# Two-layer block: routing from the logits, one exp/log table, and GpSimd making two gating products

### Which function is being tuned?

```python
# layer 0, mixer: 16 heads of 8, chunks of 16 tokens, a carried state
def step(carry, xs):
    W_in, W_out = carry
    k_h = softmax(einsum('blhd,bDhd->blhD', k_t, W_in)) * lr_t[..., 1:]
    q_h = softmax(einsum('blhd,bDhd->blhD', q_t, W_in))
    o_t = q_h @ W_out + (q_h k_h^T * mask) @ v_t
    W_out = W_out + einsum('bnhD,bnhd->bDhd', k_h, v_t)
    for _ in range(2):
        g_out, g_in = -attn(W_in, k_t, v_t), -attn(W_out, v_t, k_t)
        W_in, W_out = W_in - lr_in * g_in, W_out - lr_out * g_out
    return (W_in, W_out), o_t
# layer 0, experts: 8, top 2, weights normalised over the two
gates, indices = top_k(softmax(x @ W_router.T), 2)
gates = gates / sum(gates)
y_e = (silu(x @ wg.T) * (x @ wu.T)) @ wd          # weighted sum over the two experts
# layer 1, mixer: state space scan, 256 channels, 16 states
h = silu(conv(xp) + conv_b); delta = softplus(dlt @ dt_proj_w + dt_proj_b)
state = exp(delta * A) * state + delta * h * B;  y = sum(state * C) + h * D
# layer 1, experts: top 2 of 8 with a capacity of 640 rows per expert
slot = where(mask & (rank <= C), rank - 1, C)
```

### What does the change do?

Routing finds the two experts from the logits themselves by maxima and comparisons over all 32 row tiles at once, in place of a softmax and a maximum and an index search per tile; the two weights come from one exponential of the gap. In layer 1 the test for capacity is folded into the slot. ScalarE loads one named table that holds exponential and logarithm. In the first stage several waits and issue orders move: V is loaded in three parts, the expert table follows the slots, the reciprocal of the first norm follows the convolutions, the gate projection uses seven PSUM banks, and TensorE's waits for the expert weights move to step 3. In the recurrence GpSimd makes the gating products of tiles 0 and 1, ScalarE copies two `up` products to SBUF, and the order of GpSimd, TensorE and ScalarE changes. In front of layer 1's scan ScalarE applies Silu with the bias straight from PSUM, the residual's Silu moves into the first row, and the rank product and the projections change places.

```diff
 # dispatch (VectorE); best = first, second, gap, pick
-                o.link(dve.tensor_reduce(lmx[:], lg, AX_X, ALU.max))
-                tt(lg, lg, bc(lmx[:], 2, E), ALU.subtract).then_inc(logits_ready, 1)
+                def one_hot(j, src, top):
+                    o.link(tt(eq, src, bc(top, 2, E), ALU.is_equal))
+                    o.link(tt(eq, eq, bc(down_e[:], 1, NT), ALU.mult))
+                    o.link(dve.tensor_reduce(pick, eq, AX_X, ALU.max))
+                    o.link(tt(oh[:, j], bc(down_e[:], 1, NT), bc(pick, 2, E), ALU.is_equal))
+                o.link(dve.tensor_reduce(first, lg, AX_X, ALU.max))
+                one_hot(0, lg, first)
+                o.link(dve.scalar_tensor_tensor(others, oh[:, 0], LOWEST, lg, ALU.mult, ALU.add))
+                o.link(dve.tensor_reduce(second, others, AX_X, ALU.max))
+                tt(gap, second, first, ALU.subtract).then_inc(logits_ready, 1)
+                one_hot(1, others, second)
+                tt(mask, oh[:, 0], oh[:, 1], ALU.add).then_inc(mask_ready, 1)
                 dve.wait_ge(probs_ready, layer + 1)
-                o.link(dve.tensor_reduce(lmx[:], lg, AX_X, ALU.add))
-                o.link(dve.reciprocal(lmx[:], lmx[:]))
-                o.link(tt(lg, lg, bc(lmx[:], 2, E), ALU.mult))
-                for i in range(NT):
-                    o.mark(dve.max(top[:, i, :], lg[:, i, :]))
-                o.wait()
-                for i in range(NT):
-                    o.mark(dve.max_index(topi[:, i, :], top[:, i, :], lg[:, i, :]))
...
+                o.link(dve.tensor_scalar_add(wsum[:], gap, 1.0))
+                o.link(dve.reciprocal(w12[:, 0, :], wsum[:]))
+                o.mark(tt(w12[:, 1, :], gap, w12[:, 0, :], ALU.mult))
                 if layer == 0:
-                    unit_length_root(0)
+                    o.mark(dve.tensor_copy(xn_weight, w12[:, 0, :]))
...
-                    o.link(dve.tensor_scalar(keep, rank, float(CAP), None, ALU.is_le))
+                    o.mark(dve.tensor_scalar(keep, rank, float(CAP), float(SKIP), ALU.is_gt, ALU.mult))
                     o.link(tt(rank, rank, bc(tl[:, 2, :], 1, NT), ALU.add))
+                    o.link(tt(rank, rank, keep, ALU.add))
...
             convolve(range(2 * B, NCU))
...
+            unit_length_root(0)
+            o.wait()
             unit_length(0, K)

 # TensorE, first stage and step
-            norms(0, sq_k, 6)
+            norms(0, sq_k, 6, range(1))
             ranks(0)
+            norms(0, sq_k, 6, range(1, 4))
...
-                since(pe, gate_copied, b - 3)
-                pe.matmul(ps[:, 2 + b % 4, :], ...).then_inc(gate_ps, 1)
-            pe.wait_ge(slots_ready, 1)
-            pe.wait_ge(we_loaded, 16 * 3)
+                since(pe, gate_copied, b - 6)
+                pe.matmul(ps[:, gate_bank(b), :], ...).then_inc(gate_ps, 1)
...
                 q_sums(c, 4, HD)
+                if after and not here:
+                    o_sums(c)
                 for k in range(2):
...
-                    if k == 0:
+                    if k == 0 and not here and not after:
                         o_sums(c)
+                if here:
+                    o_sums(c)
             with pe.Fori(0, FIRST - 1) as c:
                 step(c, False)
+            pe.wait_ge(slots_ready, 2)
+            pe.wait_ge(we_loaded, 16 * 3)

 # GpSimd, recurrence
             def q_product(c):
-                pool.wait_ge(p3_ready, c)
+                pool.wait_ge(sum_begins, 2 * c + 1)
                 pool.wait_ge(q_ps, c)
...
+            def gated(c, k):
+                pool.wait_ge(gate_silu, (c - FIRST) * TPS + k + 1)
+                pool.wait_ge(up_copied, (c - FIRST) * (TPS - 1) + k + 1)
+                if k:
+                    pool.wait_ge(qh_ready, c + 1)
+                else:
+                    pool.wait_ge(sum_begins, 2 * c + 2)
+                pool.tensor_tensor(hid[:, k, :], th[:, k, :], ups[:, k, :], ALU.mult).then_inc(hid_pool, 1)
             for c in range(FIRST, NCH - 1):
+                q_product(c)
+                if FIRST < c <= AFTER:
+                    y_scatter(c - 1, 1)
                 if c < AFTER:
-                    gated_first(c)
+                    gated(c, 0)
                 if FIRST < c <= AFTER:
-                    y_scatter(c - 1, TPS - 1)
+                    y_scatter(c - 1, 2)
+                if c < AFTER:
+                    gated(c, 1)
+                    y_scatter(c, 0)
                 o_product(c)
-                q_product(c + 1)
-                if c < AFTER:
-                    for k in range(TPS - 1):
-                        y_scatter(c, k)

 # ScalarE, step
-                if not start:
-                    o_copy(c - 1)
                 if before:
                     y(c - 1, 1)
                 if here:
                     xT(c, 2)
+                if not start:
+                    o_copy(c - 1)
...
                 if here:
+                    up_copy(c, 1)
                     act.preload_act_table(ACT.Silu)
                     silu_gate(c, 0)
...
-                    act.preload_act_table(ACT.Exp)
+                    act.preload_act_table_set(EXP_AND_LOG)

 # VectorE, step
                 q_softmax()
-                gated(1)
...
-                gated(2)
+                gated_last()

 # in front of layer 1's rows: ScalarE, then TensorE
-            taps1(0, 0, 0)
+            act.preload_act_table(ACT.Silu)
+            for g in range(GD):
+                act.wait_ge(inp_ps, g + 1)
+                act.activation(h1[0][:, g, :], ps[:, in_bank(0, g), :], ACT.Silu, bias=conv_b1[:, g:g + 1]).then_inc(h1_ready, 1)
+            act.preload_act_table_set(EXP_AND_LOG)
...
             inner(0, 1)
-            pe.wait_ge(conv1_done, 2)
+            low_rank(0, 0)
+            ranks(1)
             inner(0, 2)
-            inner(0, 3)
-            pe.wait_ge(res_ready, 2)
-            low_rank(0, 0)
             pe.wait_ge(xd_copied, 1)
             delta(0, 0)
             delta(0, 1)
-            ranks(1)
+            inner(0, 3)
```

More of the change, by code:

```diff
@@ L8 @@
 I32 = mybir.dt.int32
-U32 = mybir.dt.uint32
 ALU = mybir.AluOpType
@@ L38 @@
 EPS = 1e-5
+LOWEST = -3.0e38
+EXP_AND_LOG = "natural_log_exp_and_others"
 SKIP = 1 << 20
@@ L548, in op_of, with heads_load @@
             return eng.tensor_tensor(OP, bc(EQ, 2, HD), CS.rearrange("p (D e) l -> p D e l", D=DI)[:, :, :, 1:CH + 1], ALU.mult)
[L550 to L556, removed]
+        def heads_load(eng, lo, hi, w, dst, done):
+            for b in range(lo, hi):
+                eng.wait_ge(stored[b], 16 * ((1, 0, 2).index(w) + 1))
+            eng.dma_start(dst[lo * H:hi * H, :, :],
+                          qkv_scr[w, lo:hi].rearrange("b (h e) t -> (b h) e t", h=H)).then_inc(done, 16)
         block = ctx.enter_context(nc.Block())
@@ L910, in project, with norms @@
                 pe.matmul(ps[:, 2 + cu % 4, :], wproj[:, w * P:(w + 1) * P], xnT[:, b * L:(b + 1) * L], start=True, stop=True).then_inc(proj_ps, 1)
[L912 to L917, removed]
+            def norms(n, sq, bank, pairs):
+                for k in pairs:
+                    pe.wait_ge(squared, 4 * n + k + 1)
+                    for e in (2 * k, 2 * k + 1):
+                        m = pe.matmul(ps[:, bank, :], ident[:], sq[:, e, :], start=(e == 0), stop=(e == HD - 1))
+                if k == 3:
+                    m.then_inc(norm2, 1)
             turn0(0)
@@ L1318, in _ @@
             silu(2 * B - 1)
-            act.preload_act_table(ACT.Exp)
+            act.wait_ge(k_in, 32)
+            for k in range(2):
+                square(K, sq_k, 2 * k)
+            act.preload_act_table_set(EXP_AND_LOG)
             act.wait_ge(logits_ready, 1)
-            act.activation(route[0].lg, route[0].lg, ACT.Exp).then_inc(probs_ready, 1)
-            act.wait_ge(k_in, 32)
-            for k in range(4):
+            act.activation(best[:, 2, :], best[:, 2, :], ACT.Exp).then_inc(probs_ready, 1)
+            for k in range(2, 4):
                 square(K, sq_k, 2 * k)
@@ L1332, in _, with gate @@
                 lr_copy(b)
[L1333 to L1341, removed]
+            for k in range(4):
+                silu(2 * B + k)
+                tap(2 * B + 4 + k)
+            act.wait_ge(q_in, 32)
+            for k in range(4):
+                square(Q, sq_q, 2 * k)
+                silu(2 * B + 4 + k)
             act.preload_act_table(ACT.Sqrt)
             norm_roots(1, 7)
-            act.preload_act_table(ACT.Exp)
+            def gate(b):
+                act.wait_ge(gate_ps, b + 1)
+                act.activation(gateT[:, b * L:(b + 1) * L], ps[:, gate_bank(b), :], ACT.Copy).then_inc(gate_copied, 1)
+            act.preload_act_table_set(EXP_AND_LOG)
+            act.wait_ge(lr_stored, 16)
+            for b in range(3):
+                gate(b)
             act.wait_ge(lr_in, 1)
@@ L1349, in _ @@
             act.activation(LR[:], LR[:], ACT.Ln, bias=1.0).then_inc(lr_log, 1)
```

(36 more changed lines are left out.)

134 lines of the change are left out of this document (68 added, 66 removed).

### What did one profiled run look like?

The page is one execution under the profiler, slowest core; times in us unless marked ns, Lnnn a source line. Parts: engine busy times, 40 slices in busy tenths (PEclk is TensorE's granted clock), DMA queues, the critical chain, the costliest instruction groups (busy, mean ns, idle before and its releaser), DMA issues. The chain is left out here.

```text
span 1330.5 us, 15940 instructions
## 1 busy us (share of the span) xinstructions
PE 1002.1 (75%) x3654; PEld 580.4 (44%) x3655; DVE 1224.0 (92%) x2277; ACT 718.4 (54%) x1364; POOL 701.5 (53%) x637
## 2 busy tenths in 40 slices
PE   3865347878878887787577576668899889898874
PEld 2522335555555555555445532233444444444431
DVE  7998799999999999999997779989999899989999
ACT  5654015555555555555334565457667666766741
POOL 5038732333333333333210017789789778878885
PEclk9687558889889889999877598789999899999988
DMA  9749141000000000000162124455445444543346
GB/s 304 217 115 310 58 134 41 21 20 22 21 24 18 24 16 21 24 18 18 52 204 64 32 103 129 143 141 176 159 152 182 162 140 172 163 156 139 137 150 191
DMA packets 106772, 145.49 MB, mean 109 GB/s; under 512 B 26348, under 2 KB 82425, under 8 KB 101857
## 3 DMA queue, kind: packets, MB, share of 16 engines
q1 hardware_dynamic: 90816, 114.51, 27.2%
q0 software_dynamic: 10240, 25.32, 5.9%
q10 hardware_dynamic: 5664, 5.11, 1.2%
HBM read 112.26 MB, written 39.04 MB: 114 GB/s over the span
## 5 line engine op out<-in xcount | busy, mean ns | idle before, releaser
L2126 DVE TENSOR_TENSOR ps<-ps,cv 128x512 f32<-128x512 f32 x256 | 162.4, 679 | 1.9 <-DMA cv<-bc_scr 1.9
L1160 PE MATMUL ps<-Q,ident 128*128 128x512 f32 x206 | 115.2, 649 | 24.2 <-DVE Q L2144 7.5
L985 PE MATMUL ps<-wd_a,xn 128*128 x576 | 93.9, 313 | 42.8 <-ACT xn L1374 42.8
L1392 ACT ACTIVATE x<-x 128x128 f32<-128x128 f32 (+1 forms) x127 | 32.2, 278 | 143.3 <-DVE x L1953 65.0
L782 POOL DMA_INDIRECT y_tok<-xnT,meta x72 | 72.7, 1010 | 61.6 <-ACT xnT L1380 48.9
L965 PE MATMUL ps<-wg_a,xnT 128*128 x144 | 90.9, 717 | 17.5 <-issue 11.2
L985 PEld LDWEIGHTS ps<-wd_a,xn 128*128 128x128 f32 x576 | 79.2, 213 | 56.8 <-issue 55.3
L995 PE MATMUL ps<-x,ident 128*128 128x64 f32 x512 | 73.7, 297 | 29.1 <-DMA wu_a<-in_wu_a 12.3
L760 POOL DMA_INDIRECT slots_x<-xn,sl_put x64 | 75.2, 1174 | 37.9 <-issue 18.9
L791 POOL TENSOR_TENSOR xn<-xn 128x512 f32<-128x512 f32 x24 | 30.3, 1264 | 120.7 <-DVE x L1947 111.0
L995 PEld LDWEIGHTS ps<-x,ident 128*128 128x128 f32 x512 | 73.0, 217 | 43.4 <-issue 33.4
(11 more groups left out here) (383 smaller groups left out, 3041.0 us busy)
## 6 DMA issues: line engine op xcount, KB each, us to landing
cv<-bc_scr SPq DMA_DIRECT2D x64, 512.0 KB
xn<-bc_scr SPq DMA_DIRECT2D x24, 1024.0 KB
O<-bc_scr SPq DMA_DIRECT2D x8, 1024.0 KB
slots_x<-O POOLq DMA_DIRECT2D x28, 260.0 KB, 5.6
qkv_scr<-wg_a SPq DMA_DIRECT2D x24, 256.0 KB
xnT<-slots_x SPq DMA_DIRECT2D x72, 64.0 KB
x<-in_x SPq DMA_DIRECT2D x8, 512.0 KB, 6.4
y_tok<-slots_x SPq DMA_DIRECT2D x2, 2048.0 KB, 13.8
```

The costliest lines, as they stand in the source:

```text
L985: m = pe.matmul(ps[:, 0, 0:D], hidT[:, k, f * P:(f + 1) * P], wd_a[:, bass.ds(off + f * D, D)], start=(f == 0), stop=(f == FC - 1))
L1160: pe.matmul(ps[:, 4, :], ident[:], yc_of(c, n), start=(n == 0), stop=(n == NS - 1)).then_inc(y0_used, 1)
L2126: tt(dBu(g), ps[:, 2 + g, :], b_rows[:, n % 4, :], ALU.mult).then_inc((inject0, b_used)[g], 1)
```

### How long did it take before?

| | before |
|---|---|
| median of 3 runs | 1335.31 us |
| profiled execution | 1332.25 us, span 1330.5 us |
| VectorE (DVE) busy | 1224.0 us, 92% |
| TensorE (PE) busy | 1002.1 us, 75% |
| ScalarE (ACT) busy | 718.4 us, 54% |
| GpSimd (POOL) busy | 701.5 us, 53% |
| mean granted TensorE clock | 0.873 |

### Faster or slower?

The kernel now needs 1.4% less time.

After the change the kernel takes 1316.28 us (median of four runs, 1314.59 to 1318.59), against 1335.2 us before. The ratio is 0.9857, with a 95% interval of 0.9837 to 0.9876: 18.9 us faster, where 33 were forecast and 1302 us predicted, and a little above the range of 1290 to 1315. In the two profiled executions the difference is smaller, 15.7 us of span (1330.5 to 1314.8), because the one of before, 1332.25 us, lies 3 us under its median and the one of after, 1316.51 us, does not.

A forecast was written before the change was run, and what follows sets the result against it. VectorE was taken to bound every stage the change touches. First stage 17, recurrence 8 and layer 1 8 us sum to 33 us of 1335, giving 1302 us, range 1290 to 1315.

The forecast's parts named there:

- First stage: Routing through step 0: first recurrence step 10 us earlier, 5.75 us TensorE wait gone, about 2 us less gate-copy wait; 17 us.
- Layer 1's routing: Layer 1 before the first state row: slots about 8 us earlier, but the row waits for ScalarE's softplus chain; 6 us.
- Second scan row: Layer 1's scan: VectorE's 3.79 us wait for GpSimd at 888 us shrinks by about 2 us.
- Recurrence: 24 steps: one product leaves VectorE, at most 14.5 us; about half survives ScalarE's extra copy and TensorE's later q product; 8 us.
- The relay of ScalarE and TensorE: Rival in the routed steps: relay becomes the limit, over 1.3 us a step, 32 us, giving 1337 us; slower 0.02.

### Why was the prediction right in direction and too large?

The change took the kernel from 1335.2 to 1316.3 us, a gain of 18.9 where 33 were forecast. **The gain comes from the first stage**: finding the experts from the logits and moving the wait for the expert weights bring the recurrence's second step 17.5 us earlier. **The shortfall has two large parts.** The second scan row of layer 1, where GpSimd is held up by VectorE's products, lost about 5 us that stood as a gain of 2 in the sum. And the stages around the routed steps, which the sum put at nothing, lost 9 us.

**First stage, forecast 17 us: right, 17.5.** It was said that routing without the 64 searches brings the first step about 10 us earlier, and that step 0 loses its 5.75 us wait for TensorE. Step 0 began 11.75 us earlier, and was 5.8 us shorter (22.85 to 17.08). The main part of both was shown singly: with the searches put back step 0 started 7.8 us later behind the first routing operation, and with the weight wait put back VectorE waited 6.12 us in step 0, which was 6.2 us longer. That is 14 of the 17.5; the rest, from the other moves of this stage, was not tested singly. VectorE bounded this stage, so what left its stream came off the time.

**Layer 1's routing, forecast 6 us: 7.9.** From logits to slots VectorE needs 12.15 us instead of 20.5. The scan row that follows waits for ScalarE's logarithm as forecast, but only 0.82 us.

**Second scan row, forecast 2 us gained: about 5 us lost, the largest error of a term in the sum.** The step that failed was to take a wait for GpSimd (3.79 us) as one that shrinks when GpSimd's work starts earlier. GpSimd's 64 scatters begin right behind the slots, but so does VectorE's scan row, so an earlier start moves both ends of the wait. In two variants of the change, one with the old order at the ends of the routed steps and one with the moved product back on VectorE, the scatters were held up for 6.5 and 6.9 us, against 5.8 before the change, and the wait was 3.76 and 3.77 us, as long as before.

In the change itself it grew to 7.51 us, because the scatters took longer: from the slots to the last one's end 100.1 us instead of 94.5. Fifteen of the 64 begin under a VectorE product of two SBUF tiles, before as after, and are held until that product ends (1.03 to 1.28 us instead of 0.98) or until the next one ends (1.52 to 2.01 us). Of the second, dear kind there were 5 before and 12 after, and the time held up went from 5.8 to 11.8 us. One VectorE product beside GpSimd's own products took 2.92 us where the longest took 1.86. This was shown by moving one operand of the 32 products to PSUM, at the same length: the wait fell to 0.53 us, the stretch from layer 1's logits to the end from 556.1 to 547.6 us, and the kernel to 1303.8 us (ratio 0.9784), by the ratios 9.8 less than with the change alone. The same edit on the kernel before saved 4.5 us.

What decides between the two prices is whether the second product of a pair gets in ahead of the waiting scatter. Scatters cost 1.28 us in a row (0.98 and 0.30 of issue), and a dear one 2.06; two and one are 4.62 us, the same as one pass of VectorE's loop, so that the dear pattern holds itself. But the change's timing did not choose it. In the changed kernel and the five variants of it whose products read SBUF, scatters and products start at the same distance from the slots, to some 0.02 us, up to the 13th scatter, which begins 0.5 us before the end of a pair's first product. It took 1.95 us in three of the six traces and 1.35 in the others; the first three were held up for 11.8 us in all, the others for 4.6 to 6.9. So the doubled price is bad luck as far as the runs show; what tips it stays open, and whether it falls the same way in every execution of one kernel was not tested. That the wait was no fixed amount could be read from the trace before: its scatters were already of several lengths.

The Trainium skill, page "SBUF — State Buffer", section "Who interferes with whom", has the rule: a VectorE instruction with two SBUF inputs contends with a GpSimd instruction that reads SBUF, the ports that the two engines share being an exclusive lock, and issue order decides who is blocked. The trace agrees in both directions: a scatter that starts under such a product takes up to 2.01 us instead of 0.98, a VectorE product that starts under a pair of GpSimd's takes 2.92 instead of 0.69, and with one operand of the products in PSUM 3 of 64 scatters take over 1.1 us instead of 16. Which read of the scatter it is that collides, no run here shows.

**Recurrence, forecast 8 us: 4.9 in the routed steps.** The mechanism was the one forecast: a product of 0.68 us leaves VectorE in each of 24 steps, and ScalarE's second copy makes it late in front of the table load. The forecast kept 8 of 14.5 us, so it left 6.5 for that lateness; VectorE waited 5.2 us for ScalarE's exponential in the 24 steps. The term that was missing is the same kind of collision: VectorE's small product of the gates and reciprocals meets GpSimd's new product and takes 0.363 us instead of 0.225, 0.14 us in each step and 3.3 in all. With the product back on VectorE it took 0.225 us, and the 24 steps 443.0 us instead of 437.8: moving it is worth 5.3 us. With GpSimd's product shortened and ScalarE's second copy left out, the small product took 0.225 us again, the waits for ScalarE fell from 5.2 to 1.1 us, and the steps gained another 7.9 us. The relay of ScalarE and TensorE came nowhere near the 1.3 us a step that would have cancelled the gain (for that case the prediction gave 1337 us; its own numbers, 1302 and 32, give 1334).

**Ends of the routed steps, not in the sum: about 7 us lost.** In step 3 TensorE sums the outputs before it turns the first expert tile, at the lower level of its clock (granted 0.50, 1.2 GHz): VectorE waits 3.35 us for ScalarE instead of 0.38. With the old order the step is back from 21.09 to 18.11 us; with the new order and the clock risen to its upper level in the middle of this work it was 19.8 us, so the order costs 1.7 us and the low clock under it another 1.3. At the other end the old order was worse, steps 27 to 30 taking 89.2 us instead of 86.3, so it does not explain why steps 28 and 29 are 4.2 us longer. GpSimd's output product of step 28 starts 3.4 us later behind the same operation of VectorE, since it now waits for a later product of VectorE as well, and in step 29 VectorE waits 2.97 us for TensorE's sums of it instead of 0.23. This is read from the trace; that wait was not moved in a run of its own. The 1.4 us of step 28 lie within what this step differed by between two runs of the old code (21.59 and 23.31 us).

Added up by the two traces: 17.5 (start of step 1) - 3.3 (steps 1 to 3) + 4.9 (routed steps) - 4.2 (steps 28, 29) - 1.8 in the steps and the change of layers behind them = 13.1 us at layer 1's logits, + 7.9 to its first row = 21.0, - 5.3 to the end = 15.7 us, the difference of the profiled spans. Against the 33 us of the sum, 9.3 are missing in the stages that it left out, 7.2 in the second scan row and 3.1 in the routed steps, and 2.4 came on top in the first stage and layer 1's routing. The last 1.8 us before the logits are not explained; 2 us or so differ there between runs of one code. The medians differ by 3 us more since the profiled execution of before lies 3 us under its median.

### What carries over to other kernels?

An operation moved to another engine has two prices: its time there, and what it does to the first engine's operations through what the two share. Look for instructions of one form with two lengths in the profile of before; they mark a shared thing, and a wait that hangs on them is not a fixed amount. Before a wait between two engines is forecast to shrink, ask where the two stretches that meet there start: if both start at the same point, an earlier start moves both and leaves the wait as it was. After a stage is shortened, compare the next meeting of two engines before taking the saved time as a gain: here 21 us in hand were 16 one scan row later. And where a variant's time does not fit its edit, compare the stages in the trace, since two kernels of the same time (the change, and the change with its product moved back) differed by 5 us in each of two places that cancelled.

### What did the hardware show that was not expected?

- GpSimd's indirect scatter, which moves its data by DMA, takes up to 2.01 us instead of 0.98 when it begins under a VectorE product of two SBUF tiles: it ends 0.85 us behind the end of that product or of the next. With one operand in PSUM and the product as long as before, the mean of 64 fell from 1159 to 990 ns.
- Which of the two ends frees the scatter is not set by its start: begun 0.5 us before the first product's end, at the same place of the loop to some 0.02 us, it took 1.35 us in three traces and 1.95 in three others. Once it waits for the second product the pattern repeats with VectorE's loop (4.62 us), so that kernels with the same scatters and products were held up for 4.6 to 11.8 us.
- The collision works the other way round as well: a VectorE product of 128 x 512 took 2.92 us instead of 0.69 when a pair of GpSimd's products had begun 0.14 us before it, and one of 128 x 64 took 0.363 us instead of 0.225 when it began 0.28 us before the end of one.
- GpSimd's product of 128 x 512 took 1.03 us when it read one tile twice, 1.26 us when it read two tiles.
